# FFN work between the two score products of a slot, in an attention and mixture-of-experts layer

## The diff under test

On TensorE the slot's portion of FFN work, and with it the transposition of maxima that a slot may hold, is issued between the slot's `s2_chunk` and `s1_chunk`, where it had stood behind both and behind `av_step`. On VectorE the work on FFN parts that ended one slot earlier is done ahead of the slot's maximum, where it had stood behind it.

```diff
@@ vector engine, loop over slots
+                    for k in after(u, slot, "PTSM", 1):
+                        part(u, k)
                     if u + 1 < U:
                         reduce(u + 1, slot // HG, slot % HG, (u + 1) % 2, bS1)
                     if u == 0 and slot == 1:
                         weights(NB - 1)
                     if u == 0 and slot == 3:
                         positions(NB - 1)
-                    for k in after(u, slot, "PTSM", 1):
-                        part(u, k)
@@ tensor engine, loop over slots
                     s2_chunk(u, s, j, g)
+                    for k, lo, hi in slices(u, slot):
+                        part(u, k, lo, hi)
                     if u + 1 < U:
                         s1_chunk(u + 1, s, j, g1, bS1)
                     if u == 0 and slot == 0:
                         places(NB - 1)
                     if j == 3 and s > 0:
                         av_step(u, s - 1, g)
                     if slot == 1 and u:
                         av_step(u - 1, NS - 1, (u - 1) % NG)
-                    for k, lo, hi in slices(u, slot):
-                        part(u, k, lo, hi)
```

## The program it belongs to

```python
x = L0_attn_x                       # (8, 1024, 256)
xn = _layernorm(x, axis=-1)
x = x + attn(xn, w_qkv, w_o) + ffn(xn, rw1, rb1, rw2, rb2, ew1, eb1, ew2, eb2)
# attn: 16 heads of 16, causal
scores = jnp.einsum('...hqd,...hkd->...hqk', q, k) / np.sqrt(d_model)
scores = jnp.where(causal, scores, -1e30)
out = jnp.einsum('...hqk,...hkd->...qhd', softmax(scores), v).reshape(...) @ w_o
# ffn: top 2 of 8 experts, 1024 places each
logits = relu(x @ rw1 + rb1) @ rw2 + rb2
...
h = relu(jnp.einsum('enc,ech->enh', disp, ew1) + eb1[:, None, :])
eo = jnp.einsum('enh,ehc->enc', h, ew2) + eb2[:, None, :]
y = eo[ids_f, pos_c] * (probs_f * keep)[:, None]
```

## The kernel as it stood

| | |
|---|---|
| time, median of 3 runs | 1815.36 us (1813.72 to 1816.67) |
| profiled execution | 1812.57 us, span 1810.8 us |
| PE busy | 1721.9 us (95%) |
| DVE busy | 1384.3 us (76%) |
| ACT busy | 1159.0 us (64%) |
| POOL busy | 825.1 us (46%) |
| chain that ended last | PE 84%, DVE 4%, ACT 3%, issue 3% |

### One profiled run, no edit

How to read it: one execution, slowest core, us unless ns; L and a number is a source line. 1 busy time by engine, 2 the same in 40 slices (tenths; PEclk the granted TensorE clock), 3 DMA queues, 4 the chain that set the end, 5 groups by cost and what they waited for, 6 DMA issues and landing times.

```text
span 1810.8 us, 35679 instructions
## 1 busy us (share of the span) xinstructions
PE 1721.9 (95%) x12065; PEld 1101.8 (61%) x12065; DVE 1384.3 (76%) x4047; ACT 1159.0 (64%) x2425; POOL 825.1 (46%) x822
## 2 busy tenths in 40 slices
PE   5995999998899999999999999999999999999996
PEld 3874777785365566556555655565565556555654
DVE  5673677775678888888888888888888888887871
ACT  3452544554566777677677667776776776677774
POOL 5452555555533454353344334443533443444443
PEclk9997999999899999999999999999999999999998
DMA  9568555454343545454644544454546445444412
GB/s 316 179 181 202 172 163 175 147 153 131 80 92 66 102 76 104 76 101 76 114 89 75 101 74 90 85 102 76 100 81 107 77 90 101 74 89 75 83 38 35
DMA packets 158598, 196.76 MB, mean 109 GB/s; under 512 B 26619, under 2 KB 133507, under 8 KB 158288
## 3 DMA queue, kind: packets, MB, share of 16 engines
q1 hardware_dynamic: 134192, 172.63, 41.4%
q0 software_dynamic: 24224, 21.85, 8.0%
HBM read 112.80 MB, written 93.91 MB: 114 GB/s over the span
## 4 chain that ended last, share of the span: by engine, by line
PE 84%; DVE 4%; ACT 3%; issue 3%; DMA 2%; SPq 2%; POOL 1%; DVEq 0%; ACTq 0%; POOLq 0%
PE bank L1268 20%; PE bank L1400 15%; PE bank L1421 15%; PE bank L1302 13%; PE bank L1272 5%; PE bank L1273 5%; PE bank L1274 5%; DMA xb<-in_L_attn_x_dram 2%; DVE bank L1119 2%; PE bank L1364 1%; ACT pt L878 1%; SPq L463 1%; SPq L468 1%; ACT hf L897 1%; PE bank L1385 1%
## 5 line engine op out<-in xcount | busy, mean ns | idle before, releaser
L878 ACT ACTIVATE pt<-bank 128x512 f32<-128x512 f32 (+3 forms) x1536 | 746.6, 494 | 391.7 <-PE bank L1400 362.8
L1119 DVE CUSTOM_DVE_ANT_0 bank<-bank,causal 128x128 f32<-128x128 f32 (+3 forms) x1024 | 502.6, 497 | 179.1 <-PE bank L1302 165.0
L1400 PE MATMUL bank<-qs,ks 98*128 98x512 bf16 (+3 forms) x1536 | 518.7, 338 | 11.1 <-ACT pt L878 6.3
L1302 PE MATMUL bank<-ks,qs 96*128 96x512 bf16 (+3 forms) x1536 | 502.8, 330 | 15.6 <-DVE mxA L1119 6.8
L1122 DVE TENSOR_REDUCE mxB<-bank 128x1 f32<-128x512 f32 x512 | 348.6, 688 | 47.0 <-PE bank L1302 40.1
L1400 PEld LDWEIGHTS bank<-qs,ks 98*128 98x128 bf16 x1536 | 148.4, 97 | 305.7 <-ACT pt L878 217.5
L702 POOL TENSOR_SCALAR_AFFINE_SELECT pt<-pt 128x512 f32<-128x512 f32 x256 | 168.7, 659 | 356.3 <-ACT pt L878 355.9
L1421 PE MATMUL bank<-pt,vh 128*32 128x512 f32 (+3 forms) x3072 | 329.2, 501 | 0.6 <-POOL pt L702 0.6
L724 POOL TENSOR_TENSOR hl<-hf,hh 128x512 fp32r<-128x512 f32 x128 | 163.7, 1279 | 132.6 <-ACT hh L921 132.6
L1302 PEld LDWEIGHTS bank<-ks,qs 96*128 96x128 bf16 x1536 | 150.3, 99 | 50.5 <-DVE mxA L1119 17.0
L1268 PE MATMUL bank<-w2h,hl 128*128 128x256 f32 x512 | 178.0, 348 | 0.0
(11 more groups left out here) (156 smaller groups left out, 3174.3 us busy)
## 6 DMA issues: line engine op xcount, KB each, us to landing
qk_parts<-qst SPq DMA_DIRECT2D x64, 384.0 KB, 2.6
ks<-qk_parts SPq DMA_DIRECT2D x192, 128.0 KB, 4.3
qs<-qk_parts SPq DMA_DIRECT2D x192, 128.0 KB, 6.9
v_ones<-vst SPq DMA_DIRECT2D x64, 256.0 KB
wstage<-in_L_ffn_ew_dram SPq DMA_DIRECT2D x16, 1024.0 KB, 7.9
vh<-v_ones SPq DMA_DIRECT2D x32, 512.0 KB, 3.7
disp<-fill SPq DMA_DIRECT2D x8, 1088.0 KB, 11.8
xd<-disp SPq DMA_DIRECT2D x32, 272.0 KB, 8.1
```

Of the source, the lines that this page charges most:

```text
L878: nc.scalar.activation(pt[s % 2][:, j, 0:nq], bS2[j % 2][:, 0:nq], ACT.Exp, scale=RS).then_inc(exp_done, 1)
L1119: nc.vector.tensor_tensor_reduce(bank, bank, causal[:, 512 - nk:512], 1.0, LOWEST, ALU.add, ALU.max, accum_out=dst).then_inc(s1_max, 1)
L1302: o = mm(bank[:, 0:nk], qs[g][0:KR, qt // 4, j, P * (qt % 4):P * (qt % 4 + 1)], ks[g][0:KR, kc, j, 0:nk], start=True, stop=True)
L1400: o = mm(bank[:, 0:nq], ks[g][0:KR + MROWS, kt // 4, j, P * (kt % 4):P * (kt % 4 + 1)], qs[g][0:KR + MROWS, c, j, q0 - 512 * c:512], start ...
```

## Forecast, written ahead of the run

The matrix engine was taken to set the pace, busy 197.26 of 200 us in the stretch shown. Terms: 1815.4 + 11 (stall) + 5 (low part) - 4 (maxima) = 1827 us, range 1800 to 1843.

## Timing with the edit

The edit cost 3.0% of the run time.

| | before | after |
|---|---|---|
| time, median | 1815.36 us (1813.72 to 1816.67) | 1870.74 us (1865.92 to 1872.77) |
| ratio to before | | 1.0299, 95% interval 1.0286 to 1.0313 |
| span of the profiled execution | 1810.8 us | 1870.4 us |

What follows compares the result with a forecast made beforehand.

Steps and rivals of the forecast that it cites:

- what moves is only which portion stands between which products: In TensorE's slots: score products and FFN portion still alternate with two banks each, all products stay, only waits can change.
- a gain of 4 us at the maxima: First-pass product's wait for its bank, released by the maximum, would shrink; about 4 us credited.
- The stall at the change of unit: Slot 1's transposition of late maxima would wait for the combined maximum: about 0.35 us, in 31 units 11 us.
- The dispatched chunk's low part waiting for ScalarE: On VectorE, the low part would wait for ScalarE with a maximum queued behind it; 5 us allowed.
- The strongest way to the other side: Transposition late enough anyway, portion ahead hides waits for the maximum, gaps in matmul tails close: 1798 us; faster given 0.30.

## Review

### Why the prediction had the direction right and the size wrong

**The main cause.** I forecast 1827 us, and the kernel took 1870.74. The change costs 55 us (from 1815.36), and the largest part, about 40 us, is TensorE waiting for row maxima in the fourth slot of the steps (a step is four slots, and the attention product of probabilities and values stands in its fourth). First-pass products (queries by keys, whose row maxima VectorE takes) alternate between two banks, so the fourth slot's needs the second slot's maximum. The fourth slot has an attention step and no FFN portion; with the FFN portion of the third slot moved ahead of that slot's product, only one second-pass product (keys by queries) is left to fill the time until the maximum is done. With TensorE's order changed alone the kernel took 1857.98 us, 44 above before, and the fourth slots were 1.33 us a unit longer, 40 us in 30 units. With the maxima cut to a quarter of the columns those slots were back within 0.04 us of their length before in all steps but step 8, where the chunk's low part (below) adds its own wait, and the change cost 29 us instead of 55. The direction was right for two reasons that are real but smaller, the stall and the low part below; the largest cause was not in the forecast.

**The step that failed: "what moves is only which portion stands between which products", and so I credited a gain of 4 us at the maxima.** In its place the runs showed a loss of about 40 us there: in the profiles the product's waits for maxima went from 24 to 125 us. I took the portions as equal and evenly spaced. They are not: in a step they are, for example, 2, 2, 2 and 0 matmuls. Moving a portion across its own product shifts the gap without a portion, and the unevenness meets just the pair of products that was at the edge already (1.40 us from product to product, in both kernels). The row that I read, 6.8 us of the product's waits for maxima before, tells that the maxima cost little as things stood; it doesn't tell how close they were. The durations in the same trace, 0.70 us for each masked maximum of 512 columns, with the 0.57 us from the product's start to the maximum's and 0.12 us back to the next product, would have told it.

**The stall at the change of unit: right, a little too small.** I forecast 0.35 us in each of 31 units, 11 us, because the transposition of the late maxima overtakes the maximum that it needs. With the transpositions put back where they had stood the changed kernel took 1855.93 us, 15 less. The slot grew by 0.42 us, from 1.24 to 1.66; in the rows read, the maximum came 0.07 us later too (2.33 us instead of 2.26 behind the product). About half of it is there with TensorE's order alone: with that the slot grew by 0.22 us, and the combined maximum ended 2.16 us behind that product in the mean of 30 units, where it ended 2.36 us behind it in the full change.

**The dispatched chunk's low part waiting for ScalarE: right in kind, too small.** VectorE forms this low part of the next FFN chunk from the high part that ScalarE makes, and now does so ahead of a maximum. I allowed 5 us. In the full change the excess over TensorE's order alone is 9.8 us in the fourth slot of step 8 alone, where in 9 of 30 units a product is held up by 1.10 us more; with VectorE's order changed alone the whole kernel took 1837.58 us, 24 more. The two parts of the change don't add up (44 + 24 against 55). By slots in the middle 30 units they come to 44.0 and 22.0 us against 58.5, and the first two slots of step 10 hold 9 us of that difference: they take 10.0 us more with VectorE's order alone and 0.9 in the full change. Why the full change spares them no run shows.

**The gain: real, but small.** In the third slots of steps 2 and 9 the change gives back 9.5 us in the middle 30 units, more than the 4 us that I credited, and it is outweighed. These were waits for maxima: with the maxima cut to a quarter the kernel before loses 11.8 us in these two slots. In step 9 (5.7 us) either half of the change gives back most of it alone, TensorE's order 4.3 us and VectorE's 5.6.

**The sum.** The middle 30 units take 58.5 us more. By slot, as sums over these units: 47.8 us in the fourth slots of steps 1 to 11 (40 with TensorE's order alone, which are the waits for maxima, and 8 more with VectorE's, which are the 9.8 of the chunk's low part less 1.8 elsewhere), 12.7 in the slot of the late transposition, 10.1 in the first three slots of steps 3 and 11, -7.2 in the other slots of step 0 and the first three of step 5 (both are taken up in the last section), -9.5 in the third slots of steps 2 and 9; the other slots together have the remaining 5.

**The strongest way to the other side failed** for the same reason. It was that the portion ahead of the product hides the waits for maxima, for 1798 us; here a portion ahead of the third slot's product left the fourth slot's product with none in front of it, and it waited.

### What to carry to other kernels

When work is used to fill the time between two uses of a buffer, look at the slots in which there is none: here moving the filler across the use took it from the one pair of uses that needed it. Ahead of a reorder, compare the time from one use of a bank to its next with the chain that frees it (product, hand-off, maximum, hand-off); a row of waits near zero doesn't say how much slack is left. And a short operation that was waited for by nobody can become critical when its consumer moves ahead of the work that gave it time, as the combined maximum did here.

### What the runs showed of the hardware

A portion behind a product of only 128 columns cost about 0.05 us here: the first three slots of step 3, whose second-pass product has 128 columns, went from 0.77 to 0.82 us, and in step 0, where the first-pass product has 128 columns and the portion no longer stands behind it, from 0.73 to 0.69 us. With TensorE's order changed alone it is the same, and with VectorE's alone both slots are as before. With the maxima cut to a quarter in the changed kernel they are again longer and shorter by about as much (0.83 and 0.69 us), so it hangs on no maximum. The cause may be the portion's weight load, which takes 0.19 us where a score product's takes 0.10 us; that is argued from these durations, and no run tried it alone. Steps 3 and 11 lose 10.1 us in such slots in the middle 30 units, steps 0 and 5 gain 7.2.
